# Experts' stage of a two-layer block: full token lists first, experts' weights under a new layout of the dense buffers

## The chip, the cores and the metric

One core of a Trainium2 chip runs the whole kernel. The metric is the device time of one launch in microseconds; the median of three runs stands for a kernel.

## The reference

`x` has 2 x 2048 tokens of 256 features. Two layers follow each other, each reading a layer norm of its input and adding its result to it.

```
h = layernorm(x)
q, k, v = split(rms(h) @ w_qkv.T);  q, k = rms(q), rms(k);  w = exp(k)
y = sigmoid(q) * cumsum(w * v) / (cumsum(w) + 1e-6)        # along the 2048 tokens
u, g = split(y @ w_swiglu.T);  x = x + h + u * silu(g) @ w_out.T
h = layernorm(x)                                            # mixture of experts
p = softmax(h @ gate_w.T);  the 4 largest of 16, scaled to sum 1
shared = silu_mul(h @ shared_gate_up.T) @ shared_down.T * sigmoid(h @ shared_gate_vec.T)
sparse = sum over 16 experts of (silu_mul(h @ w_gu.T) @ w_d.T) * share of that expert
x = x + shared + sparse
```

All is float32. An expert has 2 x 176 rows up and 176 down.

## The kernel before

The tokens go through in 8 chunks of 512 (`CHUNK`), in turns that overlap three parts of different chunks: "next" (first norm and q, k, v of the chunk to come), "front" (running sums, swiglu and its down product, S0 to S7 and W0, W1) and "shared" (router and shared expert of the chunk before, G0 to G5 and D0, D1). The turns are `pre`, `first`, six times `steady` in a loop, `tail` (front of chunk 8, shared of chunk 7) and `last` (shared of chunk 8). Each float32 product is three matmuls of a rounded upper part and a rest (`three`, L464): ACT copies the upper part (`hid_hi`, `ew_hi`), and POOL or DVE subtract the rest (`hid_lo`, L1286 on POOL; `ew_lo`, `lower_expert`, L1014 on DVE). Each engine has its instructions written out in one fixed order and waits on semaphores. PSUM is a ring of three bank pairs (`bank_pair`, L471): a tile's matmuls wait until the tile three places before has been read.

The router runs on DVE in two chains of small steps, each waiting for the one before: `route_a` (L951, choice of four experts) and `route_b` (L976, slots and shares). POOL then scatters every token's row, with its weights and number, four times into `listed`, a table in DRAM with a stretch for each expert (`scatter`, L1338, 16 indirect DMAs a chunk). After the last chunk each expert's stretch is cut into lists of 128 rows, 144 lists in all, empty ones included. `lists_in_use` (L1033) computes on DVE which expert and row each list has, TensorE turns the table into one partition (`lists_by_row`, L539), `lists_experts` (L1055) makes it integer and packs four experts to a number. SP writes 128 padding rows behind each expert's last row (L412 to L415).

The experts' weights (`eraw`, 352 and 192 KB an expert) are loaded by SP in `turn_` of the last turn (L392, L393), six behind the product W1 of the tail turn (`EARLIER`), two behind G5's matmuls, three and then five behind D1's. ACT makes `ew_hi` (`upper_expert`, L697): one between each two gates of the last turn, the rest behind. DVE makes `ew_lo` (`lower_expert`): five among the products, the rest behind. `eraw`, `ew_hi` and `ew_lo` lie under the dense stage's buffers, so an expert can be loaded only when what lies there has been read.

Then `groups` works 36 groups of four lists. For each list: SP loads 128 rows (`xg`, L450), TensorE turns them, multiplies by the expert's up weights, turns the hidden rows, multiplies by the down weights; ACT, DVE split and gate; POOL adds the result to `sum_a` or `sum_b` in DRAM by an indirect DMA with add (`send`, L1346), each waiting for the one before on the same target. TensorE starts the first group when all 16 `ew_lo` are done (`w_lo`). SP's first list load waits for all padding rows, for every scatter of all chunks and for the tables. At the end SP loads both sums, DVE adds them, ACT's queue stores.

## Time and profile before

| | us |
|---|---|
| median of three runs | 1127.63 (1127.12 to 1133.29) |
| profiled execution, its own time | 1135.92 |
| its span, first to last instruction | 1133.1 |
| TensorE / DVE / ACT / POOL busy | 941.4 / 679.0 / 483.6 / 608.6 |

The profile is of one execution; durations are taken from it, and times "at 649 us" are counted from the start of its span. A busy time is a sum over all stages, so what a change in one stage is worth has to be read from the wait that ends last there.

### The profile page before, as it was taken

To read this page: it belongs to the slowest core of one execution; us is meant where nothing else is said; L and a number is where in the kernel's file an instruction comes from. 1 tells how busy PE (TensorE), PEld (TensorE's weight loads), DVE (VectorE), ACT (ScalarE), POOL (GpSimd) and SP (SyncE) were. 2 spreads that over 40 slices of the span, in tenths; PEclk is the share of its full clock that TensorE was granted. 3 is DMA by queue.
4 is the path that set the end of the run, shared out by engine and by line. 5 is a ranking of instruction groups with operands and counts; after the bars stand their busy time and mean duration, and the time that the engine had idled before them with its cause. 6 is when DMAs were issued, how large, how long until landed. Compare 5 with 4: busy or idle time off the path is not lost.

```text
span 1133.1 us, 20588 instructions
## 1 busy us (share of the span) xinstructions
PE 941.4 (83%) x5544; PEld 814.8 (72%) x5545; DVE 679.0 (60%) x1614; ACT 483.6 (43%) x1023; POOL 608.6 (54%) x479
## 2 busy tenths in 40 slices
PE   3189989989989989989989978189999999999930
PEld 3078878877877876876877756179888888888830
DVE  4765965956957847848848738645444444444423
ACT  3445435335325326327327205345545555554520
POOL 4043348448357447457367374536666666666640
PEclk9599989989989989989989979689999999999975
DMA  7200102102102111111110152947677666666659
GB/s 297 75 1 19 35 9 80 56 10 75 53 21 81 37 36 66 37 47 55 37 56 28 38 199 92 301 102 119 115 118 118 115 116 117 121 115 112 104 114 375
DMA packets 73296, 104.80 MB, mean 92 GB/s; under 512 B 8336, under 2 KB 61712, under 8 KB 72752
## 3 DMA queue, kind: packets, MB, share of 16 engines
q0 software_dynamic: 26928, 37.90, 18.7%
q1 hardware_dynamic: 45184, 62.31, 17.5%
q10 hardware_dynamic: 1152, 4.19, 0.9%
q8 instruction: 17, 0.28, 0.1%
q14 instruction: 15, 0.12, 0.0%
HBM read 49.05 MB, written 55.31 MB: 92 GB/s over the span
## 4 chain that ended last, share of the span: by engine, by line
issue 31%; POOL 25%; DMA 23%; PE 10%; DVE 5%; ACT 2%; SPq 2%; POOLq 1%; DVEq 0%; ACTq 0%
DMA sum_a<-ysb,put_now 11%; POOL hid_lo L1286 9%; PE ring L468 9%; DMA sum_b<-ysb,put_now 8%; POOL listed L1341 8%; POOL res L1334 4%; DMA part<-sum_b 2%; POOL sum_a L1349 2%; POOL sum_b L1349 2%; DMA eraw<-w_down 1%; PE scr L468 1%; DMA wraw<-w 1%; DVE wlo L1011 1%; SPq L457 1%; POOL sc L1321 1%
## 5 line engine op out<-in xcount | busy, mean ns | idle before, releaser
L1286 POOL TENSOR_TENSOR hid_lo<-hid,hid_hi 128x512 fp32r<-128x512 f32 x112 | 160.2, 1438 | 205.5 <-ACT hid_hi L710 205.1
L1228 DVE SCALAR_TENSOR_TENSOR eh<-eg,xg,ring 128x176 f32<-128x176 f32 x144 | 57.2, 397 | 170.9 <-ACT eg L842 164.1
L1349 POOL DMA_INDIRECT sum_a<-ysb,put_now x72 | 111.7, 1552 | 87.4 <-DMA sum_a<-ysb,put_now 44.5
L468 PE MATMUL ring<-y_hi,whi 128*128 128x512 f32 x256 | 109.0, 426 | 50.5 <-DVE hid L934 25.8
L1341 POOL DMA_INDIRECT listed<-xrow,slot_u x128 | 128.9, 1007 | 37.1 <-issue 37.1
L1349 POOL DMA_INDIRECT sum_b<-ysb,put_now x72 | 111.7, 1551 | 56.8 <-DMA sum_b<-ysb,put_now 29.9
L468 PE MATMUL ring<-feat_hi,whi 128*128 128x512 f32 x288 | 117.5, 408 | 17.5 <-DVE hid L934 14.9
L468 PE MATMUL ring<-whi,hid_hi 128*128 128x256 f32 x448 | 127.8, 285 | 1.4 <-POOL hid_lo L1286 1.4
L468 PE MATMUL ring<-wlo,hid_hi 128*128 128x256 f32 x448 | 126.9, 283 | 0.0
L468 PE MATMUL ring<-whi,hid_lo 128*128 128x256 f32 x448 | 126.9, 283 | 0.0
L717 ACT ACTIVATE gate<-ring 128x512 f32<-128x512 f32 x112 | 66.0, 596 | 125.5 <-PE ring L468 125.4
L710 ACT CAST hid_hi<-hid 128x512 fp32r<-128x512 f32 x112 | 69.0, 618 | 108.3 <-DVE hid L934 108.1
L468 PE MATMUL ring<-feat_lo,whi 128*128 128x512 f32 x288 | 114.4, 397 | 0.0
L468 PE MATMUL ring<-feat_hi,wlo 128*128 128x512 f32 x288 | 114.2, 397 | 0.0
L934 DVE TENSOR_TENSOR hid<-gate,ring 128x512 f32<-128x512 f32 x112 | 74.4, 681 | 59.3 <-ACT gate L717 34.6
L468 PE MATMUL ring<-y_lo,whi 128*128 128x512 f32 x256 | 106.5, 416 | 0.0
L468 PE MATMUL ring<-y_hi,wlo 128*128 128x512 f32 x256 | 106.3, 415 | 0.0
L468 PE MATMUL ring<-ew_hi,xt_hi 128*128 x288 | 100.6, 349 | 4.6 <-issue 3.5
L468 PEld LDWEIGHTS ring<-y_hi,whi 128*128 128x128 f32 x256 | 51.8, 202 | 65.1 <-DVE hid L934 29.6
L856 ACT COPY ysb<-scr 128x256 f32<-128x256 f32 x144 | 53.6, 372 | 103.0 <-PE scr L468 49.7
L468 PE MATMUL scr<-ew_hi,ht_hi 96*128 x288 | 91.6, 318 | 5.8 <-DVE ht_lo L1236 5.5
L468 PE MATMUL ring<-ew_lo,xt_hi 128*128 x288 | 93.6, 325 | 0.0
(195 smaller groups left out, 2422.1 us busy)
## 6 DMA issues: line engine op xcount, KB each, us to landing
xg<-listed SPq DMA_DIRECT2D x144, 144.0 KB, 2.8
eraw<-w_up SPq DMA_DIRECT2D x16, 352.0 KB, 7.0
xin<-x SPq DMA_DIRECT2D x8, 512.0 KB, 3.5
sum_b<-padrow SPq DMA_DIRECT2D x8, 512.0 KB, 3.8
sum_a<-x SPq DMA_DIRECT2D x8, 512.0 KB, 3.0
part<-sum_a SPq DMA_DIRECT2D x8, 512.0 KB, 12.1
part<-sum_b SPq DMA_DIRECT2D x8, 512.0 KB, 13.6
out<-part ACTq DMA_DIRECT2D x8, 512.0 KB, 6.7
```

What stands on the lines that cost most here:

```text
L457: sp.dma_start(part[:, n, i, :], s[0:TOKENS, :].rearrange("(p i n) d -> i p (n d)", p=P, i=JOIN)[i]).then_inc(part_in[i], 16)
L468: mm = pe.matmul(out, lhs[a], rhs[b], start=first and n == 0, stop=last and n == 2)
L710: nc.scalar.copy(hid_hi[:, f, :], hid[:, every.index(event) % 2, :]).then_inc(*hid_top.did(turn, event))
L717: nc.scalar.activation(gate[:, i % 2, :], ring[:, slot_of(turn, event), 1, :], ACT.Silu).then_inc(*silu.did(turn, event))
L856: nc.scalar.copy(ysb[:, j, :], scr[:, b, 0:D]).then_inc(y_done[j], 1)
L934: V.tensor_tensor(hid[:, i % 2, :], gate[:, i % 2, :], ring[:, slot_of(turn, event), 0, :], ALU.mult).then_inc(*pair_done.did(turn, event))
L1011: V.tensor_tensor(wlo[:, a:b], wraw[:, a:b], whi[:, a:b].bitcast(F32), ALU.subtract).then_inc(wlo_done, 1)
L1228: V.scalar_tensor_tensor(eh[:, b, :], eg[:, b, :], xg[:, odd * GROUP + j, bass.ds(expert + WCOL, 1)], ring[:, 1, b, EI:2 * EI], ALU.mult, ...
L1286: G.tensor_tensor(hid_lo[:, f, :], hid[:, silu.events[turn.kind].index(event) % 2, :], hid_hi[:, f, :].bitcast(F32), ALU.subtract).then_in ...
L1334: i = G.tensor_scalar(res[:, t, :], xin[:, t, :], sc1[:, 7, t:t + 1], sc1[:, 2, t:t + 1], ALU.mult, ALU.subtract)
L1341: G.indirect_dma_start(out=listed, out_offset=bass.IndirectOffsetOnAxis(ap=slot_u[:, i:i + 1], axis=0), in_=xrow[:, i // TOPK, :], in_offs ...
L1349: G.indirect_dma_start(out=sums[j % SUMS], out_offset=bass.IndirectOffsetOnAxis(ap=put_now[:, at:at + 1], axis=0), in_=ysb[:, j, :], in_of ...
```

## The change

Lists are worked in two parts. `FULL` = 96 lists are certain to be full of rows of the first seven chunks whatever the router chooses; their table is computed in the tail turn (`full_lists` after product S4) and carried to the engines in the last turn (`to_engines(0)`). The remaining 48 lists get their table at the end of the last turn (`rest_lists`, `to_engines(1)`). SP's first list loads wait only for the scatters of seven chunks; the 16 padding writes move from SP's queue ahead of the late weights into the loop that loads groups 2 to 17; all scatters and pads are waited for ahead of group 24.

The dense buffers are laid out in another order and split (`whi`, `wlo`, `wraw` in two parts at column `SD0`, `hid_hi` and `hid_lo` in two parts), so that ten experts (1 to 10, `SOON`) lie under what is free after the tail turn. Those are loaded behind W1 of the tail turn, 11 to 15 (`LATER`) behind G5's matmuls and the copy of the rows, expert 0 (`LATEST`) behind G5's split. ACT copies four experts ahead of the logits of the last turn, six among its gates, six behind. DVE subtracts two ahead of `route_a`, five among the products, six behind; POOL subtracts experts 2, 4 and 5 ahead of its part of the last turn. The small tables share room with buffers that are free by then, and two memsets move from POOL to DVE.

```diff
-EARLY, EARLIER = SD0 // EW, RT0 // EW
+FULL = 96
+FULL_GROUPS = FULL // GROUP
+SOON, LATER, LATEST = range(1, 11), range(11, E), range(0, 1)
+BY_ARRIVAL = [*SOON, *LATER, *LATEST]
+ON_POOL = (2, 4, 5)
+ON_VECTOR = [e for e in BY_ARRIVAL if e not in ON_POOL]
+assert TOKENS * TOPK - CHUNK * TOPK - E * (P - 1) >= FULL * P
 RUNS, PEEL = 8, 2
 AHEAD = 11
-SPLIT_FIRST = 12
-TABLES_SET, LISTS_SET = 11, 15
...
-        whi = sb("whi", [P, WCOLS], F32R, dense)
...
         y_hi = sb("y_hi", [P, KD, CHUNK], F32R, dense)
         y_lo = sb("y_lo", [P, KD, CHUNK], F32R, dense)
-        with ExitStack() as early:
-
-            wraw = sb("wraw", [P, WCOLS], F32, early)
-        wlo = sb("wlo", [P, WCOLS], F32R, dense)
-        hid_hi = sb("hid_hi", [P, FT, CHUNK], F32R, dense)
-        hid_lo = sb("hid_lo", [P, FT, CHUNK], F32R, dense)
-
+        whi = sb("whi", [P, SD0], F32R, dense)
+        gate = sb("gate", [P, 2, CHUNK], F32, dense)
+        hid = sb("hid", [P, 2, CHUNK], F32, dense)
+        hid_hi_last = sb("hid_hi_last", [P, FT - ST, CHUNK], F32R, dense)
+        hid_lo_last = sb("hid_lo_last", [P, FT - ST, CHUNK], F32R, dense)
         xin = sb("xin", [P, TT, D], F32, dense)
         bnorm = sb("bnorm", [P, TT, D], F32, dense)
         rms = bnorm[:, :, :].rearrange("p t d -> p (t d)").rearrange("p (k n) -> p k n", k=KD)
         res = sb("res", [P, TT, D], F32, dense)
+        with ExitStack() as early:
+            wraw = sb("wraw", [P, SD0], F32, early)
+        wlo = sb("wlo", [P, SD0], F32R, dense)
         feat_hi = sb("feat_hi", [P, KD, CHUNK], F32R, dense)
         feat_lo = sb("feat_lo", [P, KD, CHUNK], F32R, dense)
+        xn2 = sb("xn2", [P, TT, D], F32, dense)
+
+        whi_sd = sb("whi_sd", [P, WCOLS - SD0], F32R, dense)
+        with ExitStack() as early:
+            wraw_sd = sb("wraw_sd", [P, WCOLS - SD0], F32, early)
+        wlo_sd = sb("wlo_sd", [P, WCOLS - SD0], F32R, dense)
+        hid_hi = sb("hid_hi", [P, ST, CHUNK], F32R, dense)
+        hid_lo = sb("hid_lo", [P, ST, CHUNK], F32R, dense)
         x1 = sb("x1", [P, TT, D], F32, dense)
-        xn2 = sb("xn2", [P, TT, D], F32, dense)
         kvend = sb("kvend", [P, KD, BATCH], F32, dense)
         wend = sb("wend", [P, KD, BATCH], F32, dense)
-        gate = sb("gate", [P, 2, CHUNK], F32, dense)
-        hid = sb("hid", [P, 2, CHUNK], F32, dense)
         st1 = sb("st1", [P, TT, 6], F32, dense)
...
-        ysb = sb("ysb", [P, GROUP, D], F32, moe)
         put_now = sb("put_now", [P, 2 * GROUP], U32, moe)
         moe.close()
+
+
+        lots = rt[:, 0:8, :].rearrange("p a b -> p (a b)").rearrange("p (e r) -> p e r", e=E)
+        em = rt[:, 8:10, :].rearrange("p a b -> p (a b)").rearrange("p (i e) -> p i e", e=E)
+        below = rt[:, 10, 0:2 * E].rearrange("p (w e) -> p w e", w=2)
+        used = st1[:, :, :].rearrange("p t s -> p (t s)")[:, 0:E + 1]
+        tab = sc1[:, 0, :].rearrange("p (l w) -> p l w", l=2)
...
+            def load_lists(g, odd):
+                for j in range(GROUP):
+                    n = g * GROUP + j
+                    at = sp.value_load(of_list[0:1, 1, bass.ds(n, 1)], min_val=0, max_val=LISTED - P)
+                    if not isinstance(g, int) or g >= 2:
+                        sp.wait_ge(put_set[j], g - 1)
+                    sp.dma_start(xg[:, odd * GROUP + j, :], listed[bass.ds(at, P), :]).then_inc(got[odd * GROUP + j], 16)
+
...
-                    sp.wait_ge(lists, 1)
-                    for e in range(E):
-                        at = sp.value_load(pad_at[0:1, e:e + 1], min_val=e * SPAN, max_val=e * SPAN + TOKENS)
-                        sp.dma_start(listed[bass.ds(at, P), :], padrow[:, :]).then_inc(pad_out, 16)
+                    expert_weights(SOON)
+
                     sp.wait_ge(*pair_full.at(turn, SHARED_UP[-1]))
-                    expert_weights(range(EARLIER, EARLY))
-
+                    sp.wait_ge(*logit_out.at(turn, "row"))
+                    expert_weights(LATER)
+
+                    sp.wait_ge(*hid_top.at(turn, SHARED_UP[-1]))
+                    sp.wait_ge(*hid_low.at(turn, SHARED_UP[-1]))
+                    expert_weights(LATEST)
                     sp.wait_ge(*pair_full.at(turn, "D1"))
-                    expert_weights(range(EARLY, EARLY + 3))
+                    sp.wait_ge(id_out, scattered(CHUNKS - 1))
+                    sp.wait_ge(pad_out, 16)
+                    sp.wait_ge(lists, FULL_SET)
+                    load_lists(0, 0)
                     store_acc()
-
-                    expert_weights(range(EARLY + 3, E))
...
+            sp.wait_ge(lists, REST_PADS_SET)
+            with sp.Fori(0, E // 2) as t:
+                for odd in range(2):
+                    at = sp.value_load(pad_at[0:1, bass.ds(t * 2 + odd, 1)], min_val=0, max_val=LISTED - P)
+                    sp.dma_start(listed[bass.ds(at, P), :], padrow[:, :]).then_inc(pad_out, 16)
+                    load_lists(t * 2 + odd + 2, odd)
+            with sp.Fori(0, (FULL_GROUPS - 2 - E) // 2) as t:
+                for odd in range(2):
+                    load_lists(t * 2 + odd + 2 + E, odd)
+
-            sp.wait_ge(lists, LISTS_SET)
-
...
-            groups(sp, group)
+            sp.wait_ge(lists, REST_SET)
+            with sp.Fori(0, (GROUPS - FULL_GROUPS) // 2) as t:
+                for odd in range(2):
+                    load_lists(t * 2 + odd + FULL_GROUPS, odd)
...
                     else:
+                        lists_by_row(0)
                         shared_up(0)
                         counts()
-                        shared_up(1, 2, 3, 4)
-                        lists_by_row()
-                        shared_up(5)
+                        shared_up(1, 2, 3, 4, 5)
                     down(turn, (("D0", 0), ("D1", 2)), SD0, SHARED_UP, late=2)
...
-            pe.wait_ge(w_lo, E)
+            pe.wait_ge(w_lo, E - len(ON_POOL))
+            pe.wait_ge(w_lo_pool, len(ON_POOL))
             pe.wait_ge(pad_rows, 2)
+            pe.wait_ge(lists, REST_SET)
...
+                    for e in BY_ARRIVAL[0:4]:
+                        upper_expert(e)
                 if turn.shared:
...
-            for e in range(ST, E):
+            act.wait_ge(*hid_low.at(Turn("last"), SHARED_UP[-1]))
+            for e in BY_ARRIVAL[4 + ST:]:
                 upper_expert(e)
...
             def lower_expert(e):
-                dve.wait_ge(w_hi, e + 1)
+                dve.wait_ge(w_hi, BY_ARRIVAL.index(e) + 1)
...
+            def list_table(part):
+
+                over = [P, E]
+                note(V.tensor_scalar(below[:, 0, :], em[:, UPTO, :], list_no[:, 0:1], None, ALU.is_le))
+                note(V.tensor_reduce(tab[:, part, 0:1], below[:, 0, :], AX_X, ALU.add))
+                note(V.tensor_tensor(below[:, 1, :], below[:, 0, :], em[:, STEP, :], ALU.mult))
+                note(V.tensor_reduce(tab[:, part, 1:2], below[:, 1, :], AX_X, ALU.add))
+                note(V.tensor_scalar(tab[:, part, 0:1], tab[:, part, 0:1], float(E - 1), None, ALU.min))
+
+            def full_lists():
+
+                count_lists(1 - P)
                 note(V.tensor_tensor_scan(em[:, UPTO, :], ones_row[:, 0:E], em[:, NLIST, :], 0.0, ALU.mult, ALU.add))
                 note(V.tensor_scalar(em[:, STEP, :], em[:, NLIST, :], float(-P), float(SPAN), ALU.mult, ALU.add))
-
-                over = [P, 2, E]
-                note(V.tensor_tensor(below[:, 0, :, :], em[:, UPTO, :].unsqueeze(1).to_broadcast(over),
-                                     list_no[:, :].unsqueeze(2).to_broadcast(over), ALU.is_le))
-                V.tensor_reduce(tab[:, 0, :], below[:, 0, :, :], AX_X, ALU.add)
-                note(V.tensor_tensor(below[:, 1, :, :], below[:, 0, :, :], em[:, STEP, :].unsqueeze(1).to_broadcast(over),
-                                     ALU.mult))
-                note(V.tensor_reduce(tab[:, 1, :], below[:, 1, :, :], AX_X, ALU.add))
-                note(V.tensor_scalar(tab[:, 0, :], tab[:, 0, :], float(E - 1), None, ALU.min))
-                note(V.tensor_tensor(tab[:, 1, :], tab[:, 1, :], list_row[:, :], ALU.add))
-                assert list_steps == TABLES_SET
-
-            def lists_experts():
-
-                dve.wait_ge(lists_t, 1)
-                note(V.tensor_copy(of_list[:, :, :, :].rearrange("o w h p -> o (w h p)"), scr[0:1, 0, :]))
...
+                note(V.scalar_tensor_tensor(em[:, BEFORE, :], em[:, NLIST, :], float(FULL), em[:, UPTO, :], ALU.add, ALU.subtract))
+                note(V.tensor_tensor(em[:, BEFORE, :], em[:, BEFORE, :], em[:, NLIST, :], ALU.min))
+                note(V.tensor_scalar(used[:, 0:E], em[:, BEFORE, :], 0.0, None, ALU.max))
+                assert list_steps == FULL_TABLES_SET
+
+            def rest_lists():
+
+                note(V.tensor_copy(pad_at, filled[0:1, :]))
+                assert list_steps == FULL_SET + 1
+                count_lists(0)
+                note(V.tensor_tensor(em[:, BEFORE, :], em[:, NLIST, :], used[:, 0:E], ALU.subtract))
+                note(V.tensor_tensor_scan(em[:, UPTO, :], ones_row[:, 0:E], em[:, BEFORE, :], 0.0, ALU.mult, ALU.add))
+                note(V.tensor_tensor(em[:, FROM, :], used[:, 1:E + 1], em[:, NLIST, :], ALU.subtract))
+                note(V.tensor_scalar(em[:, STEP, :], em[:, FROM, :], float(P), float(SPAN), ALU.mult, ALU.add))
+                list_table(1)
+                note(V.tensor_tensor(tab[:, 1, 1:2], tab[:, 1, 1:2], list_row[:, 0:1], ALU.add))
+                note(V.scalar_tensor_tensor(tab[:, 1, 1:2], used[:, 0:1], float(P), tab[:, 1, 1:2], ALU.mult, ALU.add))
+                assert list_steps == REST_TABLES_SET
+
+            def to_engines(part):
+
+                dve.wait_ge(lists_t, part + 1)
...
+                lo, n = (0, FULL) if part == 0 else (FULL, LISTS - FULL)
+                at = part * 2 * P
+                note(V.tensor_copy(of_list[:, :, lo:lo + n],
+                                   scr[0:1, 0, at:at + 2 * P].rearrange("o (w p) -> o w p", w=2)[:, :, 0:n]))
+                of4 = of_list[:, 0, lo:lo + n].rearrange("o (g j) -> o g j", j=GROUP)
+                few = slice(lo // GROUP, (lo + n) // GROUP)
+                note(V.scalar_tensor_tensor(packed[:, few], of4[:, :, 3], float(E), of4[:, :, 2], ALU.mult, ALU.add))
+                note(V.scalar_tensor_tensor(packed[:, few], packed[:, few], float(E), of4[:, :, 1], ALU.mult, ALU.add))
+                note(V.scalar_tensor_tensor(whose[:, few], packed[:, few], float(E), of4[:, :, 0], ALU.mult, ALU.add))
+                assert list_steps == (FULL_SET, REST_SET)[part]
 
             def turn_(turn):
...
+                    for e in ON_VECTOR[0:2]:
+                        lower_expert(e)
                     route_a(turn)
+                    to_engines(0)
                     for f in range(ST):
                         shared_products(f)
                         if f == 0:
                             route_b(turn)
-                            lists_in_use()
                         else:
-                            lower_expert(f - 1)
-                    lists_experts()
+                            lower_expert(ON_VECTOR[1 + f])
+                    rest_lists()
...
+                        if turn.kind == "tail" and f == 4:
+                            full_lists()
...
-            for e in range(ST - 1, E):
+            V.memset(ht_hi[64:EHP, :, :].bitcast(F32), 0.0).then_inc(pad_rows, 1)
+            V.memset(ht_lo[64:EHP, :, :].bitcast(F32), 0.0).then_inc(pad_rows, 1)
+            to_engines(1)
+            for e in ON_VECTOR[1 + ST:]:
                 lower_expert(e)
...
+                if turn.kind == "last":
+                    for e in ON_POOL:
+                        pool.wait_ge(w_hi, BY_ARRIVAL.index(e) + 1)
+                        for parts, a, b in ((P, e * EW, e * EW + EU), (EHP, e * EW + EU, (e + 1) * EW)):
+                            i = G.tensor_tensor(ew_lo[0:parts, a:b], eraw[e][0:parts, a - e * EW:b - e * EW],
+                                                ew_hi[0:parts, a:b].bitcast(F32), ALU.subtract)
+                        i.then_inc(w_lo_pool, 1)
...
-            G.memset(ht_hi[64:EHP, :, :].bitcast(F32), 0.0).then_inc(pad_rows, 1)
-            G.memset(ht_lo[64:EHP, :, :].bitcast(F32), 0.0).then_inc(pad_rows, 1)
```

## Rows read from the trace of the kernel before

**Rows 1.** The page's part 2: busy tenths of TensorE in 40 slices of 28.3 us.
```profile
PE   3189989989989989989989978189999999999930
```
**Rows 2.** The page's part 4: the chain of waits that ended last, by engine.
```profile
issue 31%; POOL 25%; DMA 23%; PE 10%; DVE 5%; ACT 2%; SPq 2%; POOLq 1%; DVEq 0%; ACTq 0%
```
**Rows 3.** Busy time by stretch around the hole; last three: granted clock, DMA, GB/s.
```profile
core 0: us, PE busy (x) PEld busy (x) DVE busy (x) ACT busy (x) POOL busy (x), PEclk, DMA share, GB/s
...
670.00:675.00 5.00, 3.49 (x12) 2.10 (x13) 2.67 (x4) 0.00 (x0) 3.78 (x5) 0.50 1.01 318
...
695.00:700.00 5.00, 5.00 (x20) 3.45 (x18) 5.00 (x8) 4.35 (x9) 3.14 (x2) 0.66 0.34 120
...
710.00:715.00 5.00, 2.77 (x21) 2.57 (x21) 3.69 (x10) 1.30 (x2) 3.92 (x5) 1.00 0.97 309
...
730.00:735.00 5.00, 0.00 (x0) 0.00 (x0) 3.01 (x5) 2.59 (x4) 0.00 (x0) 0.50 1.05 293
```
**Rows 4.** The chain of waits in order of time, 735 to 745 us: start, us, what.
```profile
722.99 14.64 DMA eraw<-w_down
...
737.65 1.31 ACT ew_hi L700 x2
...
738.98 1.49 DVE ew_lo L1017 x2
...
743.13 2.12 PE ring L468 x6
```
**Rows 5.** The tile ew_hi (ns min/median/max, first and last start), and the page's groups.
```profile
L468 PE MATMUL ring<-ew_hi,xt_hi x288: 320/326/656, 743.1 to 1083.8; 128*128 x144
...
L1349 POOL DMA_INDIRECT sum_a<-ysb,put_now x72 | 111.7, 1552 | 87.4 <-DMA sum_a<-ysb,put_now 44.5
```
**Rows 6.** Instructions of DVE in order of time, old list code: start, us, what, idle.
```profile
690.52 0.17 DVE L1037 TENSOR_TENSOR em<-filled,first_slot 128x16 f32<-128x16 f32 x1
...
692.17 0.19 DVE L1041 TENSOR_TENSOR_SCAN em<-ones_row,em 128x16 f32<-128x16 f32 x1
```
**Rows 7.** The same of POOL, end of the tail turn.
```profile
649.77 1.30 POOL L1286 TENSOR_TENSOR hid_lo<-hid,hid_hi 128x512 fp32r<-128x512 f32 x1 [5.04 <-ACT hid_hi L710]
...
655.92 1.30 POOL L1286 TENSOR_TENSOR hid_lo<-hid,hid_hi 128x512 fp32r<-128x512 f32 x1
...
667.25 1.06 POOL L1311 TENSOR_TENSOR sc<-sc,power 128x4 f32<-128x4 f32 x1
```
**Rows 8.** The same of DVE and POOL together, a stretch of route_b in the last turn.
```profile
686.16 0.23 DVE L986 SCALAR_TENSOR_TENSOR rt<-rt 128x64 f32<-128x64 f32 x1
...
686.48 1.30 POOL L1286 TENSOR_TENSOR hid_lo<-hid,hid_hi 128x512 fp32r<-128x512 f32 x1 [9.35 <-ACT hid_hi L710]
686.68 1.19 DVE L986 SCALAR_TENSOR_TENSOR rt<-rt 128x64 f32<-128x64 f32 x1
```
**Rows 9.** The same of ACT, then of DVE, last turn.
```profile
676.33 0.57 ACT L779 COPY lgt<-scr 32x512 f32<-32x512 f32 x1 [22.19 <-PE scr L468]
...
681.47 1.05 ACT L751 COPY xrow<-xn 128x1024 f32<-128x1024 f32 x1 [3.62 <-DMA listed<-xrow,slot_u]
...
677.89 0.29 DVE L954 COPY lg<-scr 128x128 f32<-128x128 f32 x1 [3.14 <-ACT sig L762]
...
693.76 0.69 DVE L934 TENSOR_TENSOR hid<-gate,ring 128x512 f32<-128x512 f32 x1
```
**Rows 10.** The same of ACT, then of DVE, around G5.
```profile
703.06 0.60 ACT L717 ACTIVATE gate<-ring 128x512 f32<-128x512 f32 x1 [1.61 <-PE ring L468]
...
706.31 2.43 DVE L1017 TENSOR_TENSOR ew_lo<-eraw,ew_hi 128x704 fp32r<-128x704 f32 x2
```
**Rows 11.** DMAs issued from 667 to 669 us: KB each, median us to landing.
```profile
eraw<-w_down SPq DMA_DIRECT2D x2, 192.0 KB, 7.7
listed<-xrow,slot_u POOLq DMA_INDIRECT x2, 6.6
```
**Rows 12.** SP's queue in order of time; and the page's DMA issues.
```profile
691.46 17.67 SPq L415 DMA_DIRECT2D listed<-padrow  x16
...
listed<-padrow SPq DMA_DIRECT2D x16, 144.0 KB, 1.7
```

94 lines of the change are left out of this document (43 added, 51 removed).

## Prediction

> **What bounds the kernel now.** I read the page first. The tenths by slice [rows 1] show two long stretches with TensorE at 9 and one hole between them, slice 26 (708 to 737 us) with a 1, and a 7 and an 8 ahead of it. The chain of waits [rows 2] then says who paces what: in the experts' stage a scatter-add's DMA and POOL's next issue, before it POOL and TensorE. The windows [rows 3] cut the hole: 670 to 675 us is full of DMA (six experts' weights beside the scatter of chunk 7), TensorE is busy for 2.77 of the 5 us from 710, so that it ends the last shared product near 713 us, and until 735 us the DMA share is 0.97 to 1.05 while TensorE does nothing at half its clock. The chain in the hole [rows 4] is the last expert's load (issued 722.99, 14.64 us), its copy on ACT (1.31), its subtraction on DVE (1.49), then 2.7 us of turning rows; the experts' matmuls begin at 743.13. So 30 us are idle, and their last wait is for weights. The experts' stage itself is 144 lists between 743.1 and 1083.8 us [rows 5]: 340.7/143 = 2.38 us a list. POOL's issue of one scatter-add is 1.55 us, and the 72 of one target had 87.4 us of idle time before them, most of it for the DMA of the one before [rows 5]: POOL and the scatter-adds' DMA pace each other.
>
> **What the change leaves alone.** Up to the product S4 of the tail turn every instruction stays; the new layout changes addresses. I price it at 0, hidden by nothing since nothing is added. The number of lists stays 144 and so do their matmuls. What can move is (a) the tail turn, (b) the last turn, (c) the hole, (d) the pace of the lists.
>
> **(a) Tail turn: later by 3.5 us.** full_lists puts 15 waiting steps on DVE between S4 and S5. The old list code is in the trace [rows 6]: its first three steps (subtract, compare, reduce) take 1.65 us, from 690.52 to 692.17, later ones 0.21 us each with their wait (0.18 us steps 0.03 us apart). 1.65 + 12 x 0.21 = 4.2 us. POOL's hid_lo of S4 runs from 649.77 to 651.07 [rows 7], inside this. Such a subtraction stops DVE: in [rows 8] the same scalar_tensor_tensor takes 0.23 us at 686.16 and 1.19 us at 686.68, where POOL's hid_lo has begun at 686.48. That is 1.0 us more. The Trainium skill ("SBUF — State Buffer", section "SBUF: two separate sides") says why: VectorE and GpSimd share a port pair under an exclusive lock, and an instruction of VectorE with two SBUF inputs or in a two-port mode waits out the other's whole instruction; by that rule every two-input step that meets POOL costs what is left of POOL's, which is what these two rows show. S5's product moves from 649.0 to 649.0 + 4.2 + 1.0 = 654.2. Behind it: product 0.7, ACT's hid_hi 0.6, POOL's hid_lo(S5) to 656.8, hid_lo(S6) to 658.1, one scatter 1.2, hid_lo(S7) to 660.7; before, hid_lo(S7) ended at 657.22 [rows 7]. So POOL is 3.5 us late, and its eight scatters and the power at 667.25 [rows 7] with it. TensorE's branch is late by 3.0: W0 starts when S5 frees its bank (654.9), waits for hid_lo(S6) at 658.1, then has 3.6 us left and ends at 661.7 against 658.7; W1 follows. The later branch counts: the power goes from 667.25 to 670.75, and xn2 behind it. Bounds: 0 if all 4.2 us fell in DVE's idle time, 5.2 if none did.
>
> **(b) Last turn: the second product, G1, later by 6.6 us.** What goes: the old list steps between route_b and G1: with the copy of pad_at ahead of the step at 690.52 some 3.4 us up to 693.76 [rows 6, 9]. What comes:
> - ACT copies four experts before it copies the logits. The loads leave 3.0 us later than before; the fourth (w_down issued 668.44) took 7.7 us to land [rows 11], so 668.44 + 3.0 + 7.7 = 679.1, copy 1.3, 680.4; the logits, copied at 676.33 [rows 9], are ready 3.5 later at 679.8. Cost 0.7 (between 0 and 4.0, were the fourth to land like the sixth). Behind the tanh, route_a goes from 677.89 to 682.1.
> - Ten experts instead of six are queued at 668 us (5.6 MB; at 0.32 MB/us of [rows 3], with the scatters, until about 691). The last scatter of chunk 7, issued at 676.17 + 3.5 = 679.7, then lands like those of 667 to 669 us, 6.6 us later [rows 11], at 686.3 and not 681.47, where ACT's row copy waited for it [rows 9]. Row copy and the odds 1.3: gate G0 at 687.6, before at 681.47 + 1.1 = 682.6.
> - DVE takes two experts (1.5 us each) in its 3.1 us of idle time before route_a [rows 9]: 0 if they have landed, 1.5 if one hasn't. I take 0.
> - POOL takes three experts. 128x512 is 1.30 us, so 704 columns are 1.8 and one expert 3.1 us. After its last scatter (680.7) POOL runs experts 2 and 4 until 686.9. route_a starts at 682.1; its first 0.8 us (a PSUM copy, the maxima) run beside them, the other 2.8 us are two-input steps and wait: done at 689.7. Unblocked it would be 685.7, so this costs 4.0 (0 to 4.8).
> - to_engines(0), four steps, 1.2 us, meets POOL's expert 5 (after ACT's copy, 689.5 to 692.6): done at 693.2. Product G0 ends at 693.9.
> - route_b is as before, 6.5 us with one block: G1 at 700.4 against 693.76.
>
> TensorE waits through all this: counts needs the selection (about 689), and G3 needs G0. The clock falls as it did at 695 us (0.66 in [rows 3], after 3.8 us without a matmul); its cost there, some 2 us for one tile, is covered by DVE both times.
>
> **(c) The hole: experts begin 7.4 us earlier.** From G1 to G5 the work is as before, so the expert behind G5's product, which ended at 706.31 + 2.43 = 708.7 [rows 10], ends at 715.3. rest_lists, 15 steps, 4.2 + one block 1.0: 720.5. TensorE ends D1 at 713.1 + 6.6 = 719.7, covered. DVE's two D sums 1.8: 722.4. Two memsets, on POOL 0.52 each, I take 0.3 on DVE (0.1 to 0.5): 723.0. to_engines(1) 1.1: 724.1. Six experts at 1.49: 733.0, against 740.47 [rows 4]: 7.4 us. Do the weights come in time? Experts 11 to 15 leave with pair_full(G5), just before the gate at 703.06 [rows 10]: 702.9 + 6.6 = 709.5. In the old hole ten experts landed in 713.1 to 737.65, 2.7 us each, so five are in at 713.5 + 4 x 2.7 = 724.3. Expert 0 leaves after hid_lo(G5), some 7 us later, and lands at 727; with ACT and DVE 729.9. DVE decides by 3.1 us. The list loads no longer wait for chunk 8's scatter, and the 16 pads no longer hold SP's queue (17.67 us, [rows 12]) ahead of the weights. Next late is DVE.
>
> **(d) The pace.** The 16 pad writes move in among the list loads of groups 2 to 17. Each is 144 KB and lands in 1.7 us [rows 12]; SP issues one in 1.1 us with four loads of 1.1 in a group of 9.5 us, so SP has room. On DMA a pad takes 0.147/0.32 = 0.46 us. If none is ahead of a scatter-add the cost is 0, if all are ahead with the full landing 16 x 1.7 = 27. A scatter-add's DMA is on the chain for under half of the time, and TensorE and POOL are as near: I take 1.0 in all.
>
> **Sum:** -7.4 + 1.0 = -6.4 us. The profiled execution took 1135.92 us (span 1133.1), so 1129.5, or -0.56%. Its time is 0.7% above the median of the three runs; on 1127.63 the same share gives 1121.3 us.
>
> **Rivals.**
> 1. *POOL's experts fall into gaps and the backlog holds nothing up.* For it: POOL is idle for long stretches of the last turn, 9.35 us before 686.48 [rows 8]. Then gate G0 waits only for the later logits, 686.8, G1 is at 694.6, everything in (c) is 5.8 us earlier: -13.2 + 1.0, that is 1115.5. Against: POOL's waits open just when route_a runs.
> 2. *The weights stay the last wait.* Ten experts, scatters and eight list loads share DMA that is already at 0.97 to 1.07. If the late six take the 14.6 us of the last one in the old hole [rows 4], expert 0 lands at 731 and the start is at 736 to 740: gain 0 to 4, about 1125.
> 3. *Slower: the pads (and the tighter start) stretch the lists.* POOL's issue and its waits fill the 2.38 us, and TensorE is at nine tenths or more there [rows 1, 5], so there is little to absorb a delay in 16 groups. It decides from 7.4/16 = 0.46 us a pad, just its own DMA time. At 0.9 us a pad: +14.4 - 7.4 = +7, 1134.6. Against: each pad would have to cost twice its own DMA time on the chain.
>
> **How the numbers follow.** Forecast 0.5 (gain 3 to 10 us), rival 1 0.2, rival 2 0.15, rival 3 0.15. No change means within 0.5%, 5.6 us, about what a measurement of this kernel can tell. Of the forecast's 0.5, 0.3 is beyond 5.6 us; with rival 1, faster is 0.5. Within: 0.2 of the forecast, 0.15 of rival 2, 0.02 of rival 3: 0.37. Slower 0.13. Range 1111 to 1132: below, rival 1 with (a) also free; above, half of rival 3.
>
> **What would show it.** (a) full_lists from 649 to 654 us and xn2 at 671.9; (b) route_a's steps stretched to 1 to 2 us beside ew_lo on POOL, G1 near 700; (c) matmuls of experts from 735.7, with DVE's ew_lo without idle time before; (d) first to last list still 341 us. I am wrong if route_a keeps the 3.6 us that it took from 677.89 to 681.5 (rival 1), if DVE waits for ACT and ACT for eraw before the start (rival 2), or if the 144 lists take over 345 us (rival 3).

## The result, and the profile after

The changed kernel takes 1125.51 us (median of 12 runs, 1118.31 to 1130.42) against 1129.14 us (12 runs, 1126.27 to 1133.29) for the kernel before: ratio 0.9954, 95% interval 0.9933 to 0.9975, so 5.2 us (2.8 to 7.6) less. Timed a second time it stood at 0.9953 (0.9928 to 0.9978). Forecast were 6.4 us less. The interval lies clear of zero, but 5.2 us is less than the 5.6 us below which the prediction spoke of no change; it gave that 0.37 and faster 0.5. Of the 4.2 us by which the forecast of 1121.3 lies below the median, 1.2 are gain that did not come and 1.5 are the base (the three runs shown ahead of it lie that much under the twelve); the last 1.5 are the difference between this ratio and that of the two medians, 0.9968. One run below, the profiled one of experiment 5, counts as slow (1130.25 us, the five others of that kernel 1112.24 to 1124.76) and is left out of its time and ratio.

The profiled execution took 1124.12 us, its span is 1122.4. The page answers [rows 1, 2] with

```profile
PE   3189989989989989989989967599989999998930
...
issue 31%; POOL 23%; DMA 22%; PE 11%; DVE 8%; ACT 2%; SPq 1%; POOLq 1%; DVEq 0%; ACTq 0%
```

The hole in TensorE's line is no longer a single slice with a 1 but a 6, 7, 5: the last turn has more gaps, the stretch behind it fewer. DVE's share of the chain rose from 5 to 8%. The tile `ew_hi`, as in [rows 5], and POOL's last scatter-add:

```profile
L500 PE MATMUL ring<-ew_hi,xt_hi x288: 322/326/658, 731.6 to 1073.2; 128*128 x144
...
1083.20 1.55 POOL L1429 DMA_INDIRECT sum_b<-ysb,put_now  x1 [0.30 <-issue]
```

To compare executions, I count from DVE's product S4 of the tail turn, the last thing that both kernels do alike; "+20.4" or "20.4 us behind S4" is such a time. Its place in the span differs from one execution to the next whatever the kernel (648.35 and 646.46 us in two profiles of the kernel before, 641.41 to 650.78 in those with the new layout), and goes with the granted clock of the dense stage. Two windows over it, first of the changed kernel in its second profile, where S4 is at 650.69, then of the experiment where it is at 641.41 (time, then busy time of PE, PEld, DVE, ACT, POOL, then clock, DMA share and GB/s):

```profile
0.00:640.00 640.00, 555.42 (x2917) 463.35 (x2919) 439.19 (x882) 269.72 (x387) 329.80 (x287) 0.94 0.16 55
...
0.00:640.00 640.00, 555.17 (x2958) 464.20 (x2960) 446.31 (x901) 273.22 (x393) 333.55 (x290) 0.96 0.16 55
```

TensorE is busy for the same 555.2 to 555.4 us of the 640, but ends 2958 matmuls in them at a mean clock of 0.96 and 2917 at 0.94, and S4 lies 9 us apart. So no difference of whole spans is used below.

| us behind S4 | before, two profiles | forecast | after, two profiles |
|---|---|---|---|
| xn2 | 20.0, 20.0 | 23.5 | 22.7, 22.7 |
| ACT's copy of the rows | 33.1, 32.0 | 37.9 | 37.15, 37.3 |
| G1 | 45.4, 45.2 | 52.0 | 50.4, 50.4 |
| first expert's matmul | 94.8, 94.2 | 87.4 | 86.4, 86.4 |
| lists, first to last | 340.7, 338.1 | 341.7 | 341.6, 342.5 |
| last scatter-add issued | 445.7, 442.4 | | 438.0, 439.3 |

In the table, xn2 is DVE's step that writes the normed rows for the last turn, and G1 is DVE's second product of that turn. The start is 8.1 us earlier and the last scatter-add 5.4 (means), which is what the timed runs show. DVE of the changed kernel in order of time, then POOL, ACT and SP (start, us, what, idle time before it and what ended it):

```profile
645.18 0.69 DVE L972 TENSOR_TENSOR hid<-gate,ring 128x512 f32<-128x512 f32 x1
645.79 0.17 DVE L1075 SCALAR_TENSOR_TENSOR rt<-filled,first_slot 128x16 f32<-128x16 f32 x1
...
647.44 0.50 DVE L1092 TENSOR_TENSOR_SCAN rt<-ones_row,rt 128x16 f32<-128x16 f32 x1
...
650.21 1.29 DVE L972 TENSOR_TENSOR hid<-gate,ring 128x512 f32<-128x512 f32 x2
...
679.43 3.75 DVE L999 TENSOR_TENSOR odds<-lg,top 128x64 f32<-128x64 f32 x1
683.10 0.21 DVE L1002 TENSOR_TENSOR rt<-lg,top 128x64 f32<-128x64 f32 x1
...
685.48 1.65 DVE L1012 TENSOR_TENSOR rt<-rt 128x64 f32<-128x64 f32 x1
...
695.62 0.69 DVE L972 TENSOR_TENSOR hid<-gate,ring 128x512 f32<-128x512 f32 x1
...
720.38 8.54 DVE L1055 TENSOR_TENSOR ew_lo<-eraw,ew_hi 128x704 fp32r<-128x704 f32 x12
```

```profile
646.60 1.29 POOL L1359 TENSOR_TENSOR hid_lo<-hid,hid_hi 128x512 fp32r<-128x512 f32 x1 [5.03 <-ACT hid_hi L744]
...
676.18 1.09 POOL L1421 DMA_INDIRECT listed<-xrow,slot_u  x1 [0.30 <-issue]
677.29 5.79 POOL L1368 TENSOR_TENSOR ew_lo<-eraw,ew_hi 128x704 fp32r<-128x704 f32 x4
685.33 2.95 POOL L1368 TENSOR_TENSOR ew_lo<-eraw,ew_hi 128x704 fp32r<-128x704 f32 x2 [2.24 <-ACT ew_hi L734]
...
739.75 1.61 POOL L1429 DMA_INDIRECT sum_a<-ysb,put_now  x1 [10.60 <-ACT ysb L894]
...
749.05 1.55 POOL L1429 DMA_INDIRECT sum_a<-ysb,put_now  x1 [1.10 <-DMA sum_a<-ysb,put_now]
```

```profile
682.33 1.05 ACT L785 COPY xrow<-xn 128x1024 f32<-128x1024 f32 x1 [3.76 <-DMA listed<-xrow,slot_u]
...
712.15 7.30 ACT L734 CAST ew_hi<-eraw 128x704 fp32r<-128x704 f32 x12 [3.29 <-POOL hid_lo L1359]
```

```profile
717.85 4.09 SPq L422 DMA_DIRECT2D xg<-listed  x4
```

The first table takes 645.79 to 650.21 us. In route_a a step that is worth 0.2 us takes 3.75 (3.32 in the second profile): it ends when POOL's four subtractions do, at 683.1. At the end ACT copies six experts without waiting for a load (7.30 us for 12 pieces) and is done at 719.45; DVE begins its twelve pieces at 720.38 and runs them without idle time. So DVE is the last wait, as forecast. The four loads of the first lists are issued by 721.94 and TensorE turns the first rows at 720.30, ahead of DVE's end at 728.9.

### The profile page after: what moved, and what is told of

Read it like the earlier page. It is cut to its first block, busy times and chain, and to the rows that moved or that the text cites. A ratio compares the mean times of both kernels' runs of the same rounds, so it can differ in the third digit from the quotient of the medians.

```text
span 1122.4 us, 20641 instructions
## 1 busy us (share of the span) xinstructions
PE 940.4 (84%) x5544; PEld 814.6 (73%) x5545; DVE 685.3 (61%) x1632; ACT 483.1 (43%) x1023; POOL 615.5 (55%) x483
## 4 chain that ended last, share of the span: by engine, by line
issue 31%; POOL 23%; DMA 22%; PE 11%; DVE 8%; ACT 2%; SPq 1%; POOLq 1%; DVEq 0%; ACTq 0%
DMA sum_a<-ysb,put_now 14%; PE ring L500 9%; POOL hid_lo L1359 7%; POOL listed L1421 7%; DMA sum_b<-ysb,put_now 5%; POOL res L1414 4%; DMA part<-sum_b 2%; POOL sum_a L1429 2%; POOL sum_b L1429 2%; DVE ew_lo L1055 1%; PE scr L500 1%; POOL hid_lo_last L1359 1%; DVE hid L972 1%; DMA eraw<-w_down 1%; DMA wraw<-w 1%
## 5 line engine op out<-in xcount | busy, mean ns | idle before, releaser
L1359 POOL TENSOR_TENSOR hid_lo<-hid,hid_hi 128x512 fp32r<-128x512 f32 x96 | 138.4, 1450 | 176.3 <-ACT hid_hi L744 176.1
L1421 POOL DMA_INDIRECT listed<-xrow,slot_u x128 | 131.4, 1027 | 37.1 <-issue 37.1
L744 ACT CAST hid_hi<-hid 128x512 fp32r<-128x512 f32 x96 | 59.1, 618 | 110.6 <-DVE hid L972 110.5
L500 PE MATMUL ring<-ew_hi,xt_lo 128*128 x288 | 93.7, 325 | 0.0
L500 PE MATMUL scr<-ew_lo,ht_hi 96*128 x288 | 81.3, 282 | 0.0
L500 PE MATMUL scr<-ew_hi,ht_lo 96*128 x288 | 81.1, 282 | 0.0
```

Source lines behind the costliest of these rows:

```text
L500: mm = pe.matmul(out, lhs[a], rhs[b], start=first and n == 0, stop=last and n == 2)
L744: nc.scalar.copy(hid_hi_c(f), hid[:, every.index(event) % 2, :]).then_inc(*hid_top.did(turn, event))
L1359: G.tensor_tensor(hid_lo_c(f), hid[:, silu.events[turn.kind].index(event) % 2, :], hid_hi_c(f).bitcast(F32), ALU.subtract).then_inc(*hid_l ...
L1421: G.indirect_dma_start(out=listed, out_offset=bass.IndirectOffsetOnAxis(ap=slot_u[:, i:i + 1], axis=0), in_=xrow[:, i // TOPK, :], in_offs ...
```

## The experiments

Theory T: the start moves because (i) the lists no longer wait for chunk 8's scatters and (ii) ten experts come early, while the tail table, POOL's subtractions and the queue of ten loads each push G1 back and pay part of it away. Rivals: one of (i), (ii) gives it alone; the pads stretch the lists. Each kernel below is the changed one with the edit shown, or the one named.

### 1. The kernel before once more

> The kernel before, unchanged, against itself, with a second profile of it. In the two profiles at hand S4 of the tail turn begins at 648.35 us (before) and 645.18 (after), although nothing is changed ahead of it. If this is the spread between runs, the ratio here is 1.000 within 0.002 and S4 lies anywhere from 644 to 649 us; if the new layout of the buffers makes the dense stage faster, S4 is at 648 +- 0.5 again. From S4 to the first expert matmul 94.8 us +- 0.5 as in the first profile, and 340.7 +- 1 for the lists.

Measured 1129.61 us, 0.9986 (0.9952 to 1.0019). Its profile supplied the second values of the table. The start is at +94.2, near the 94.8 expected, but the lists took 338.1 us where 340.7 within 1 were expected: two profiles of one kernel differ by 2.6 us there.

### 2. The first table behind S7

```diff
-                        if turn.kind == "tail" and f == 4:
+                        if turn.kind == "tail" and f == FT - 1:
                             full_lists()
```

> The changed kernel with full_lists behind product S7 instead of S4 of the tail turn, where DVE then waits 4.9 us for W0. My theory (the 15 steps lie on the path of S5 to S7): from S4 to xn2 20.0 us as before the change and not 22.7; the start of the experts comes 2.7 us earlier, the ratio to the kernel before falls from 0.9954 to 0.993. Rival (POOL's scatters in the tail turn, 8 x 1.27 us, set the norm's time whatever DVE does): 22.7 stays, ratio 0.995.

Measured 1122.97 us, 0.9928 (0.9901 to 0.9955). xn2 is back at +20.4, 2.3 us earlier than after, but G1 is at +50.2 and the first matmul at +86.2, as before the edit. DVE, then POOL of this kernel:

```profile
654.02 1.58 DVE L1092 TENSOR_TENSOR_SCAN rt<-ones_row,rt 128x16 f32<-128x16 f32 x1
...
675.31 7.60 DVE L1055 TENSOR_TENSOR ew_lo<-eraw,ew_hi 128x704 fp32r<-128x704 f32 x2 [1.03 <-ACT ew_hi L734]
...
683.66 0.23 DVE L999 TENSOR_TENSOR odds<-lg,top 128x64 f32<-128x64 f32 x1
```

```profile
654.24 1.30 POOL L1359 TENSOR_TENSOR hid_lo_last<-hid,hid_hi_last 128x512 fp32r<-128x512 f32 x1
...
675.80 5.75 POOL L1368 TENSOR_TENSOR ew_lo<-eraw,ew_hi 128x704 fp32r<-128x704 f32 x4
```

DVE's second expert, two pieces of 0.7 us, meets POOL's four and takes 7.60 us, 7.00 of them its first piece; route_a starts no earlier. So the price of the table in the tail is real (2.3 us at xn2) and hidden behind POOL's block. The time is 2.9 us lower than this profile's start would give. The intervals of this and of the changed kernel overlap, but the mean of these 12 runs (1122.3) also lies 2.9 under that of the 24 of the changed kernel (1125.2, experiment 9). In the profile the lists take 339.7 us and the last scatter-add stands at +436.0, against +438.0 and +439.3: what gain there is lies behind the start, and its cause is open.

### 3. No expert on POOL

```diff
-ON_POOL = (2, 4, 5)
+ON_POOL = ()
```

> The changed kernel with all 16 lower parts on DVE, none on POOL. My theory (a subtraction of POOL stops DVE's two-input steps for its whole length, so what POOL takes is paid on DVE): the step that took 3.75 us in route_a takes 0.23, route_a 3.6 us in all, G1 is 45.8 us behind S4 instead of 50.4, and the three more subtractions (4.5 us) at the end bring the start back to where it was, within 1 us: 0.995 to 0.996. Rival (POOL's share is a real relief): the start is 4.5 us later and the ratio 0.9995. Rival (weights are the last wait): G1 earlier, DVE waits at the end for ACT, ratio 0.994 to 0.997 with idle time ahead of the last ew_lo.

Measured 1127.07 us, 0.9973 (0.9946 to 1.0001); G1 at +46.5 (3.9 earlier), first matmul at +86.7. DVE of this kernel:

```profile
680.33 0.23 DVE L998 TENSOR_TENSOR odds<-lg,top 128x64 f32<-128x64 f32 x1
...
716.94 12.76 DVE L1054 TENSOR_TENSOR ew_lo<-eraw,ew_hi 128x704 fp32r<-128x704 f32 x18
```

The step of 3.75 us is back to 0.23 and G1 comes 3.9 us earlier: POOL's subtractions do cost the last turn what the forecast's block of 4.0 us said. But the same three experts now stand at the end of DVE's chain, 12.76 us in place of 8.54: 4.2 lost, 3.9 won. POOL's help costs what it saves.

### 4. The first list loads wait for all scatters again

```diff
-                    sp.wait_ge(id_out, scattered(CHUNKS - 1))
+                    sp.wait_ge(id_out, scattered(CHUNKS))
```

> The changed kernel, but the first list load waits for the scatters of all eight chunks, as the kernel before did: the new layout and the early weights alone (the first lists are then no longer early). POOL issues the last scatter at 728.1 us. If it lands like those in the crowded hole (6 us): loads from 735, first expert matmul near 742, 10 us later than in the changed kernel, ratio 1.004. If the scatters land in 2.5 us now that weights are in already: loads from 732, start near 737.5, +6, ratio 1.001. If the early lists are worth nothing: 0.995.

Measured 1134.33 us, 1.0033 (1.0003 to 1.0063): a little slower than the kernel before. First matmul at +94.05, behind this load of SP:

```profile
732.08 4.09 SPq L422 DMA_DIRECT2D xg<-listed  x4
```

Without (i), 7.6 of the 8.4 us are gone and the costs stay.

### 5. Both repairs together

The table behind S7, no expert on POOL, and three experts on DVE ahead of route_a in place of two (`ON_VECTOR[0:3]`, the later ones shifted by one).

> full_lists behind S7 and nothing on POOL together, and DVE takes three experts ahead of route_a instead of two. In the run with only the table moved, xn2 was 2.3 us earlier, but DVE's next subtraction then took 7.6 us beside POOL's four and G1 came no earlier; with nothing on POOL G1 was 46.5 us behind S4. My theory (the two costs hide each other: DVE pays for POOL's subtractions whenever they start): G1 at 44.2 us behind S4, first expert matmul at 86.7 - 2.3 - 1.5 = 82.9 us behind S4 (86.4 in the changed kernel), ratio 0.9923. Rival (the third expert has not landed): start at 84.4, idle time of DVE ahead of its ew_lo, ratio 0.9935. Rival (the moved table gains nothing in any case): 85.2, ratio 0.994.

Measured 1120.33 us, 0.9901 (0.9866 to 0.9935), 5 runs; the positions are from a sixth, profiled run. xn2 +20.4, G1 +46.4, first matmul +84.9: G1 is no earlier than in experiment 3 though xn2 is. ACT says why, here and (second line) in experiment 6, whose last turn is the same up to G1:

```profile
688.32 1.05 ACT L784 COPY xrow<-xn 128x1024 f32<-128x1024 f32 x1 [6.31 <-DMA listed<-xrow,slot_u]
...
682.12 1.05 ACT L787 COPY xrow<-xn 128x1024 f32<-128x1024 f32 x1 [6.19 <-DMA listed<-xrow,slot_u]
```

The copy of the rows waits 6.31 us for chunk 7's last scatter to land, at +37.5 (6.19, +36.7 in experiment 6). With the other two costs gone, this scatter is the last wait of gate G0; whether the queue of ten loads makes it late is asked in experiment 10.

### 6. The rest of the table under the first group

Experiment 5 and: all but the first step of `rest_lists`, the two memsets and `to_engines(1)` move from the end of the last turn behind the last subtraction, spread over group 0.

```diff
-            to_engines(1)
             for e in ON_VECTOR[2 + ST:]:
                 lower_expert(e)
...
+                            if j < 2:
+                                next(rest)
+                            elif j == 2:
+                                to_engines(1)
```

> The kernel with both, and besides 14 of rest_lists' steps, to_engines(1) and the two memsets leave DVE's path ahead of the last subtractions: they stand behind them and among the first group's work; TensorE turns the second table inside group 0. If DVE's chain is what sets the start: 3.6 + 1.1 + 0.8 = 5.5 us earlier, first expert matmul at 77.4 us behind S4; some 2 us come back in group 0; ratio 0.989 to 0.990. Rival (weights, copied by ACT, are then last: its last copy ended 74.3 us behind S4 in the changed kernel, 72 here): start not before 72 + 1.5 + 2.7 = 76.2, so nearly the same. Rival (POOL paces the lists and is busy with scatters until 82 us behind S4): the start comes earlier but the last list does not; ratio as with both, 0.992.

Measured 1124.5 us, 0.995 (0.9921 to 0.998), 7 runs. The first matmul came at +79.7, 5.2 us earlier than in experiment 5, and the time was not lower. POOL's first and fifth scatter-add:

```profile
737.04 1.61 POOL L1439 DMA_INDIRECT sum_a<-ysb,put_now  x1 [11.81 <-ACT ysb L896]
...
746.30 1.55 POOL L1439 DMA_INDIRECT sum_a<-ysb,put_now  x1 [1.06 <-DMA sum_a<-ysb,put_now]
```

From the first matmul (725.1) to the first scatter-add are 11.9 us, in the changed kernel 8.2 (731.6 to 739.75). The table's steps stand between those of the first group, and 3.7 us are gone by the first list that ends. At the fifth scatter-add 1.4 of the 5.2 us are left (100.9 us behind S4 against 102.3 in experiment 5), which timed runs in these numbers cannot tell; the two intervals overlap.

### 7. Four more writes beside each pad

Four copies of 128 KB beside each of the 16 pads, to rows of DRAM that nobody reads, 64 in all.

```diff
+                    for more in range(4):
+                        sp.dma_start(picked[bass.ds(t * (8 * P) + (odd * 4 + more) * P, P), :], padrow[:, 0:D]).then_inc(pad_out, 16)
```

> The changed kernel with four more writes of 128 KB behind each of the 16 pads, to a part of DRAM that nobody reads: 64 more DMAs of the pads' kind in groups 2 to 17. The prediction put the 16 pads at 1.0 us in all. By that the 64 cost 4 us: the 144 lists take 345.5 us instead of 341.6, ratio 0.999. If every byte of DMA counts (0.41 us each) 26 us: ratio 1.018. If the pads are covered: 341.6 and 0.9955. SP has 9.5 us a group and then needs 9 x 1.1 = 9.9 for its DMAs, so that up to 0.4 us a group, 6 us, may be SP's and not DMA's.

Measured 1128.76 us, 0.9988 (0.9965 to 1.0011). Start +86.1, lists 344.0 us:

```profile
L502 PE MATMUL ring<-ew_hi,xt_hi x288: 322/326/658, 730.1 to 1074.1; 128*128 x144
```

Against 341.6 and 342.5 that is 1.5 to 2.4 us for 64 writes; by the ratios (0.9988 against 0.9954, on 1131.6 us) 3.8. So 0.02 to 0.06 us a write, 0.4 to 1.0 us for the change's sixteen. The lower figure is no more than two profiles of one kernel differ by, and with the intervals of the two ratios the 64 could cost up to some 7 us, 0.11 a write. Rival 3 needed 0.46 us a pad.

### 8. Only six experts early

```diff
-                    expert_weights(SOON)
+                    expert_weights(range(1, 7))
...
-                    expert_weights(LATER)
+                    expert_weights(range(7, E))
```

ACT and DVE then have two experts in the last turn's products and the rest behind.

> The changed kernel, but only six experts are loaded behind the tail turn's W1, as before; experts 7 to 15 leave together behind G5's matmuls, and their copies and subtractions stand at the end. If early weights matter as the prediction has it: the nine and expert 0 land at 2.5 us each from 706 to 729, DVE has ten subtractions left and ends them at 733 or at the last landing + 2.8, first expert matmul 91 us behind S4, 4 to 5 us later than in the changed kernel, ratio 0.9995. Rival (the early lists alone bring the gain): 86.4, ratio 0.9955. Rival (without early weights nothing is won): 94.5, ratio 1.002.

Measured 1129.25 us, 0.9986 (0.9964 to 1.0009); first matmul at +89.3, 2.9 us later than after. ACT of this kernel:

```profile
685.66 1.05 ACT L786 COPY xrow<-xn 128x1024 f32<-128x1024 f32 x1 [1.99 <-DMA listed<-xrow,slot_u]
...
732.49 1.30 ACT L734 CAST ew_hi<-eraw 128x704 fp32r<-128x704 f32 x2 [0.63 <-DMA eraw<-w_down]
```

and DVE's last 20 pieces take 14.13 us from 722.93. So (ii) is worth 2.9 us of start, and without it the change is not told from the kernel before. The end of this one profile does not show it: its lists took 339.6 us and the last scatter-add stands at +438.7, where the changed kernel has it.

The kernel also tests theory T's queue of loads. With six in it the copy of the rows stands at +35.25 in place of 37.15 and 37.3, and yet G1 is at +50.5 as before the edit. In the changed kernel the ten loads alone do not push G1 back; POOL's subtractions are still there (the step that waits for them in route_a takes 3.89 us) and hold it.

### 9. The changed kernel again

> The changed kernel itself, for a second profile and beside the next two on one chip. If the parts read from its first profile are no accident of one execution: xn2 22.7 us, G1 50.3, the row copy 37.1 and the first expert matmul 86.3 us behind S4, each within 0.5; lists 341.5 +- 1.5; ratio 0.9954 within 0.003. Where S4 itself lies (644 to 651 in the profiles so far) is not the change's.

Measured 1125.52 us, 0.9953 (0.9928 to 0.9978), the second column of the table.

### 10. Four of the ten loads later

On experiment 5, for its last wait:

```diff
-                    expert_weights(SOON)
+                    expert_weights(SOON[0:6])
+                    sp.wait_ge(*logit_out.at(turn, "row"))
+                    expert_weights(SOON[6:])
```

> The kernel with table behind S7 and nothing on POOL, and of the ten early experts only six leave behind W1, the other four when ACT has copied the rows. There G0 waited for the row copy (37.5 us behind S4, 33.1 before the change), which waits for chunk 7's scatters among the loads. My theory (ten experts' loads ahead of the scatters hold them back, and this is what is last once the two other costs are gone): row copy at 33.5, G1 at 43 instead of 46.4, first expert matmul at 81.5 instead of 84.9 us behind S4, ratio 0.987. Rival (the scatters land late whatever is queued, as they are issued late): row copy at 36 or more, nothing gained. Rival (the four later experts reach ACT's gates too late): G3 or G4 later, start at 84 to 86.

Measured 1120.82 us, 0.992 (0.9891 to 0.9949), 6 runs. ACT, DVE, a window and POOL of this kernel:

```profile
678.27 1.05 ACT L786 COPY xrow<-xn 128x1024 f32<-128x1024 f32 x1 [2.20 <-DMA listed<-xrow,slot_u]
```

```profile
682.57 0.69 DVE L973 TENSOR_TENSOR hid<-gate,ring 128x512 f32<-128x512 f32 x1 [1.84 <-ACT gate L752]
```

```profile
675.00:680.00 5.00, 4.74 (x16) 3.46 (x17) 4.15 (x20) 1.49 (x4) 0.13 (x1) 0.50 0.39 131
```

```profile
736.27 1.61 POOL L1430 DMA_INDIRECT sum_a<-ysb,put_now  x1 [11.74 <-ACT ysb L895]
...
745.87 1.55 POOL L1430 DMA_INDIRECT sum_a<-ysb,put_now  x1 [1.29 <-DMA sum_a<-ysb,put_now]
```

The copy of the rows moved from +37.5 to +33.6 and waits 2.20 us instead of 6.31: the queue of loads did cost 3.9 us there (3.3 by the profile of experiment 12). G1 gained only 1.2 (+45.2), less than expected, and 0.3 against experiment 6, where it was at +45.5. The product G0 on TensorE is now late: it runs at a granted clock of 0.50 (1.2 GHz), and DVE waits 1.84 us for its gate. The forecast had called that clock covered by DVE; with DVE's own delays gone it is not. First matmul +83.8. By time this kernel is not told from experiment 5.

### 11. And the rest of the table among groups 0 and 1

On experiment 10, as experiment 6 but TensorE's part and `to_engines(1)` in group 1. The last turn up to G1 is that of experiment 10.

> The same, and the steps of the rest's table stand among the products of groups 0 and 1, TensorE turns it in group 1, memsets behind the last subtraction. In the earlier run with it under group 0 the first expert matmul came 5.2 us earlier but the first scatter-add 11.9 us behind it, not 8.2, as TensorE waited for the table ahead of its first down product. Expected: first expert matmul 5 us ahead of the kernel of the run before, 76.5 us behind S4, first scatter-add 9 us behind it, lists 342, ratio 0.983. Rival (weights last: expert 0 or 15 not in): DVE idle ahead of the last ew_lo, start 78 or more. Rival (POOL, scattering until 80 us behind S4, and its pace set the end): the lists take 2 to 4 us longer and the ratio stays at 0.987.

Measured 1125.05 us, 0.9952 (0.9929 to 0.9975). The first matmul is the earliest of all, +77.9, and the lists take 348.5 us. A window that begins 30.4 us behind S4, as that of experiment 10 does, then DVE and POOL:

```profile
671.80:676.80 5.00, 5.00 (x19) 3.48 (x18) 4.46 (x22) 1.55 (x4) 0.09 (x1) 0.72 0.26 95
```

```profile
677.30 0.69 DVE L977 TENSOR_TENSOR hid<-gate,ring 128x512 f32<-128x512 f32 x1 [0.30 <-ACT gate L756]
...
705.30 11.31 DVE L1060 TENSOR_TENSOR ew_lo<-eraw,ew_hi 128x704 fp32r<-128x704 f32 x16
```

```profile
706.31 11.14 POOL L1432 DMA_INDIRECT listed<-xrow,slot_u  x1 [0.30 <-issue]
...
728.39 1.61 POOL L1440 DMA_INDIRECT sum_a<-ysb,put_now  x1 [2.10 <-ACT ysb L899]
...
742.57 1.55 POOL L1440 DMA_INDIRECT sum_a<-ysb,put_now  x1 [5.32 <-ACT ysb L899]
```

In this execution TensorE's clock is back earlier than in experiment 10 (0.72 in the window, not 0.50), DVE waits 0.30 us for gate G0 instead of 1.84, and G1 stands at +43.1, 2 us earlier, though the copy of the rows stands at +33.6 in both. That is what one would see if the clock is the last wait there.

From the first to the fifth scatter-add are 14.2 us (9.3 in the changed kernel), 5.32 of them one wait for group 1's first list. The fifth stands 101.2 us behind S4, within 0.1 of where it stands in experiment 10, whose first matmul was 5.9 us later. The whole gain at the start is given back within five lists. The table's steps stand among them, and TensorE's clock falls again there (0.83 and 0.74 from 730 to 738 us; 1.00 from the first to the fifth scatter-add of experiment 10); how the loss divides between the two is not shown. What follows is paced by POOL and the scatter-adds' DMA as in every kernel here. That the time is 4 us above experiment 10's is more than the profile's 2.6 us at the last scatter-add (+436.2 against +433.6); why the pace behind the fifth differs (335.1 against 332.4 us) is open. It varies by as much between two profiles of one kernel (333.7 and 330.5 before).

### 12. Experiment 10 again

> The kernel of the four later loads once more, in more runs, to tell whether it is faster than the changed kernel at all. The changed kernel stood at 0.9954 and 0.9953 of the kernel before, each to within 0.0023. Theory (the start of the lists that its profile showed, 2.6 us nearer to the product S4 than in the changed kernel, is real and is kept): ratio between 0.990 and 0.993, that is 1120 to 1123 us, and in the profile G1 at 45 us and the first expert's matmul at 83.8 us behind S4 (each within 0.5), the last scatter-add at 433 to 436 us behind it. Rival (the six runs of before were a lucky draw and the lists give the 2.6 us back): ratio 0.995 and the last scatter-add at 438 to 439 us behind S4, as in both profiles of the changed kernel.

Measured 1121.14 us, 0.991 (0.9875 to 0.9945), 6 runs. G1 +44.9, first matmul +83.4, last scatter-add +434.6, all as the theory said. The twelve runs of this kernel have mean 1121.1 us and none is above 1123.63; the 24 of the changed kernel have mean 1125.2. So it beats both: about 4 us under the changed kernel (4.4 on the chip where both ran) and 9 to 10 under the one before. It is not told from experiments 2 (mean 1122.3) and 5 (1119.8), so the times do not say which of its four edits earns the gain; the positions do, as far as the start goes.

## Why the forecast held, and where it missed

- **(a) Tail turn, +3.5.** Measured +2.7 at xn2. The steps took 4.4 us; the forecast had 5.2, of which 1.0 was for meeting a subtraction of POOL. The stall is there but cost 0.3: the scan takes 0.50 us instead of 0.19 and ends with POOL's `hid_lo` at 647.9. In experiment 2 the same scan takes 1.58 and again ends when POOL's piece does (655.6 and 655.5). How much of POOL's instruction is left when a step meets it sets the price, and here it was the end. Experiment 2 gives 2.3 of the 2.7 back. Right in kind, a little too large.
- **(b) G1, +6.6.** Measured +5.0 to +5.2. The copy of the rows was to be 4.8 late and was 4.0 and 5.3; route_a was to be blocked for 4.0 us and experiment 3 gives 3.9 back at G1. How it is blocked was not as described: the forecast stretched several steps to POOL's single pieces, the trace shows one step that waits for what is left of all four. The late copy of the rows, which the forecast had beside it, was not what G1 waited for (experiment 8). The remaining 1.5 is the tail's 0.8 and smaller waits.
- **(c) The start, -7.4.** Measured -8.4 in the first pair of profiles, -7.8 in the second. From G1 to the first matmul 35.3 us were forecast and 36.0 measured, so the surplus came from (b), which was priced too high: from G1 on, the change brought 0.7 us less than forecast. DVE is last, as said, and experiments 6 and 11, which take steps off DVE there, shorten the way from G1 to the first matmul by 4.4 and 3.8 us. But it is last by more: by 8 us (728.9 against 719.45 and 1.5 for the last subtraction), not 3.1. The late loads were to leave 61.2 us behind S4 (709.5) and left at 57.0 (702.13), because G5's gate on ACT moved by 2.7 us (703.06 before, 54.7 behind S4, and 702.58 after, 57.4), not by the 6.6 of G1 that the forecast gave it. The step was too pessimistic by 4 us, and did no harm, since that chain was covered.
- **(d) The pace, +1.0.** Lists 341.6 and 342.5 us against 340.7 and 338.1, +2.7 in the mean. The seven other profiles with the pads among the loads and nothing else added to the groups (experiments 2 to 5, 8, 10, 12) have 339.6 to 342.6; over all nine the mean is 341.1, +1.7, with 3 us of spread. Experiment 7 puts the pads' own part at 0.4 to 1.0. The rest, if it is one, is not attributed.
- **The sum** -6.4, measured -5.2 (-7.6 to -2.8). The signs of all four terms held; (a) and (b) were overpriced by 0.8 and 1.5 us ((b) includes (a)), (d) perhaps underpriced by as much. Of the two terms in the sum, (c) brought 8.1 us in the mean of the profiles, 0.7 more than forecast, and (d) took 2.7, 1.7 more.
- **Rivals.** 1 (POOL's experts in gaps) fell with the 3.75 us step. 2 (weights last) fell with ACT's 12 pieces without a wait. 3 (pads) fell with experiment 7. The kernel of experiment 4 shows how near the slower side was: one wait decides between 0.995 and 1.003.
